# A new order of work in the slots of an attention layer, with softmax row sums taken by ScalarE's accumulator

## The edit

On TensorE both halves of the Q and K chain come first in a slot, then scores, transposes, V chain and output chains, and the product with V last. Six of the eight V chains ahead of slot 0 move into slots 1 to 6. ScalarE has a new order, and starts the first normalization of a tile three slots ahead of its transposes. The exponentials write the row sums through `accum_out`; VectorE's sum is gone. The second normalization goes from ScalarE to GpSimd, in four pieces. The shifts of the other engines, the mask's place and its copy (now issued by GpSimd) follow.

```diff
 # sync
-                        if k == 15:
-                            sy.wait_ge(s_mask, 2)
...
-                    for m in range(4):
-                        store_v(m)
-                        load_v(m)
+                    store_v(0)
+                    load_v(0)
                     for n in range(LAST):
+                        if n in (3, 5, 7):
+                            store_v((n - 1) // 2)
+                            load_v((n - 1) // 2)
 # gpsimd
+                    def apply2(m, q):
+                        part = slice(256 * q, 256 * (q + 1))
+                        g.tensor_scalar(xn2[m % 2][:, part], xt[m % XBUF][:, part],
+                                        mv2[m % 2][:, 0:1], rs2[:], ALU.subtract, ALU.mult
+                                        ).then_inc(s_xn2, 1)
...
-                        m = tile_at(n, -16)
-                        if m is not None and m >= 4:
+                        m = 4 if n == 1 else tile_at(n, -18)
+                        if m is not None:
                             norm1(m)
...
+                        for q in range(4):
+                            m = tile_at(n, 11 + q)
+                            if m is not None:
+                                apply2(m, q)
 # tensor
+            def v_work(n):
+                b, i = divmod(n, 8)
+                if 1 <= n <= 6:
+                    return (n + 1) // 2, (n + 1) % 2
+                if 1 <= b <= NB - 2 and i % 2 == 0:
+                    return 2 * (b + 1) + i // 4, i // 2 % 2
+                return None
...
+                    t.wait_ge(s_castd, 16)
+                    v_chain(0, 0)
                     t.wait_ge(s_castd, 20)
-                    for m in range(4):
-                        v_chain(m, 0)
-                        v_chain(m, 1)
+                    v_chain(0, 1)
...
+                        if ahead:
+                            chain(u, w, c, 0, (b + 1) % 2)
+                            chain(u, w, c + 1, 1, (b + 1) % 2)
                         if n < NS:
                             scores(n)
                         m = tile_at(n, -14)
-                        if m is not None and m >= 4:
+                        if m is not None:
                             transposes(m)
-                        if ahead:
-                            chain(u, w, c, 0, (b + 1) % 2)
-                        if 0 <= n - 3 < NS:
-                            values(n - 3)
-                        if ahead:
-                            chain(u, w, c + 1, 1, (b + 1) % 2)
-                        if ahead and i % 2 == 0:
-                            v_chain(2 * (b + 1) + i // 4, i // 2 % 2)
+                        work = v_work(n)
+                        if work is not None:
+                            v_chain(*work)
                         for half, shift in ((1, 9), (0, 7)):
                             m = tile_at(n, shift)
                             if m is not None:
                                 out_chain(m, half)
+                        if 0 <= n - 3 < NS:
+                            values(n - 3)
 # scalar: now evict_o, evict_v, apply1, evict_qk, exponentials
+                        k = n - 4
+                        if 0 <= k < NS:
+                            a.wait_ge(s_pv, k + 1)
...
+                            evict_o(k, 0)
+                            evict_o(k, 1)
+                        work = v_work(n - 1)
+                        if work is not None:
+                            evict_v(*work)
+                        m = 4 if n == 1 else tile_at(n, -17)
+                        if m is not None:
+                            apply1(m)
+                        if 1 <= b <= NB - 2:
...
+                            evict_qk(16 + 8 * (b - 1) + i, (qb, kb)[i % 2], i // 2 * 2,
+                                     (b + 1) % 2, 2)
                         if n < NS:
                             a.wait_ge(s_max, n + 1)
+                            if n >= 2:
+                                a.wait_ge(s_rc, n - 1)
                             if n >= 3:
                                 a.wait_ge(s_sc, n - 2)
                             for q in range(4):
                                 ins = a.activation(ee[n % 3][:, q * 128:(q + 1) * 128],
                                                    pS[n % 2][:, q * 128:(q + 1) * 128],
                                                    AF.Exp, bias=nm[n % 4][:, q:q + 1],
-                                                   scale=1.0)
+                                                   scale=1.0,
+                                                   accum_out=sm[n % 2][:, q:q + 1])
                             ins.then_inc(s_exp, 1)
...
 # vector: now reciprocal, transpose, row maxima, then the rest
                         k = n - 1
                         if 0 <= k < NS:
                             v.wait_ge(s_exp, k + 1)
-                            v.tensor_reduce(
-                                sm[k % 2][:].rearrange("p (g c) -> p g c", c=1),
-                                ee[k % 3][:].rearrange("p (g c) -> p g c", g=4),
-                                AX.X, ALU.add).then_inc(s_sum, 1)
-                            v.wait_ge(s_sum, k + 1)
                             v.reciprocal(rc[k % 4][:], sm[k % 2][:]).then_inc(s_rc, 1)
...
-                        m = tile_at(n, -14)
+                        m = tile_at(n, -13)
                         if m is not None and m >= 4:
                             evict_t(m)
-                        m = tile_at(n, -17)
-                        if m is not None and m >= 5:
+                        m = 4 if n == 0 else tile_at(n, -19)
+                        if m is not None:
                             stats1(m)
```

More of the change, by code:

```diff
@@ L85, in build_program @@
         s_rs1 = sem("s_rs1")
-        s_rs2 = sem("s_rs2")
         s_xn = sem("s_xn")
@@ L98, in build_program @@
         s_exp = sem("s_exp")
-        s_sum = sem("s_sum")
         s_rc = sem("s_rc")
@@ L151, in build_program @@
             rs1 = [sb(f"rs1_{i}", [128, 1], F32) for i in range(2)]
-            rs2 = [sb(f"rs2_{i}", [128, 1], F32) for i in range(2)]
+            rs2 = sb("rs2", [128, 1], F32)
             nr1 = [sb(f"nr1_{i}", [128, 1], F32) for i in range(2)]
-            nr2 = [sb(f"nr2_{i}", [128, 1], F32) for i in range(2)]
             pS = [e_(nc.psum_tensor(f"pS{i}", [128, 512], F32)) for i in range(2)]
@@ L188, in load_x @@
                             sy.wait_ge(s_x1s[m % XBUF], 16 * (m // XBUF))
-                            sy.wait_ge(s_xn2, m - XBUF + 1)
+                            sy.wait_ge(s_xn2, 4 * (m - XBUF + 1))
                         sy.dma_start(xt[m % XBUF][:], x_in[m * 128:(m + 1) * 128, :]
@@ L261, in _ @@
                                          ).then_inc(s_x1s[m % XBUF], 16)
-                        m = tile_at(n, 13)
+                        m = tile_at(n, 15)
                         if m is not None:
-                            sy.wait_ge(s_xn2, m + 1)
+                            sy.wait_ge(s_xn2, 4 * (m + 1))
                             if m >= 2:
@@ L301, in norm2 @@
                         g.wait_ge(s_st2, m + 1)
+                        chained(g.tensor_scalar(ve2[:], mv2[m % 2][:, 1:2], EPS, None, ALU.add))
+                        chained(g.tensor_tensor(rs2[:], ve2[:], nhalf[:], ALU.pow))
                         if m >= 2:
-                            g.wait_ge(s_xn2, m - 1)
-                        rstd(mv2[m % 2], ve2, rs2[m % 2], nr2[m % 2]).then_inc(s_rs2, 1)
+                            g.wait_ge(s_x2s[m % 2], 16 * (m // 2))
+                    def apply2(m, q):
[3 more added lines that the diff above has]
+                                        ).then_inc(s_xn2, 1)
                     def cast_weight(i):
@@ L321, in _ @@
                     g.memset(vg[:], 0.0).then_inc(s_const, 1)
+                    g.wait_ge(s_mask, 2)
+                    for t_ in (qb, kb):
+                        g.dma_start(cols(t_, 8, 64, 8192, 1024, [[1024, 7], [1, 1024]]),
+                                    cols(t_, 8, 64, 8192, 0, [[0, 7], [1, 1024]])
+                                    ).then_inc(s_mrow, 16)
                     g.wait_ge(s_castd, 18)
@@ L528, in apply1 @@
                                      ).then_inc(s_xn, 1)
[L530 to L536, removed]
                     for m in range(4):
@@ L546, in _ @@
                         evict_qk(8 + u, kb, u, 0, 1)
-                    for m in range(4):
-                        evict_v(m, 0)
-                        evict_v(m, 1)
+                    evict_v(0, 0)
+                    evict_v(0, 1)
                     for n in range(LAST):
                         b, i = divmod(n, 8)
-                        ahead = 1 <= b <= NB - 2
+                        k = n - 4
+                        if 0 <= k < NS:
+                            a.wait_ge(s_pv, k + 1)
+                            if k % 4 == 0 and k >= 8:
```

(55 more changed lines are left out.)

## The computation

```python
x = x + attn(layernorm(x))
x = x + ffn(layernorm(x))        # x: (4, 8192, 1024)

def attn(x):                     # 16 heads of 64
    Q, K, V = x @ Wq.T, x @ Wk.T, x @ Wv.T
    scores = einsum('bshd,bstd->bsht', Q, K) / 8     # 16 x 16 for each token
    out = einsum('bsht,bstd->bshd', softmax(scores), V)
    return out @ Wfc.T

def ffn(x):                      # hidden size 3072, weights are integers / 127
    return (silu(x @ wg.T) * (x @ wu.T)) @ wd.T
```

## The kernel as it stood

| what | value |
|---|---|
| time, median of 3 runs (lowest to highest) | 1732.75 us (1732.06 to 1734.5) |
| the profiled execution: its time, its span | 1731.73 us, 1730.1 us |
| spans and mean TensorE clock of the cores | 1686.0 us at 0.977 (core 4) to 1730.1 us at 0.954 (core 1) |
| busy over the span: PE, DVE, ACT, POOL | 1585.9, 619.9, 607.5, 247.8 us |
| 300 to 500 us, slots with projections: PE, DVE, ACT, POOL busy | 177.2, 130.5, 149.5, 80.0 us, clock 0.92 |
| of that, second normalization on ACT (L534) | 12.4 us |
| 780 to 1730 us, feed-forward: PE busy | 946.3 us of 950, clock 1.00 |

### One profiled run, no edit

How to read it: one execution, slowest core, us unless ns; L and a number is a source line. 1 busy time by engine, 2 the same in 40 slices (tenths; PEclk the granted TensorE clock), 3 DMA queues, 4 the chain that set the end, 5 groups by cost and what they waited for, 6 DMA issues and landing times.

```text
span 1730.1 us, 25923 instructions; the slowest of 8 cores (1686.0 to 1730.1 us)
## 1 busy us (share of the span) xinstructions
PE 1585.9 (92%) x8832; PEld 842.9 (49%) x8832; DVE 619.9 (36%) x1079; ACT 607.5 (35%) x1350; POOL 247.8 (14%) x405
## 2 busy tenths in 40 slices
PE   6578888888888897399999999999999999999999
PEld 3256666666665664144444444444444444444444
DVE  4276666666666667221111111121111121111121
ACT  5367777777777777211011010010010110110110
POOL 2144433344432323100000000000000000000000
PEclk9979989999999998699999999999999999999999
DMA  9847787778843323495210300300300300300101
GB/s 263 192 106 145 139 147 137 137 149 144 146 97 89 74 64 85 134 321 129 84 38 6 116 1 13 109 1 23 100 1 25 97 1 37 85 1 37 61 1 49
DMA packets 205632, 155.01 MB, mean 90 GB/s; under 512 B 170960, under 2 KB 170960, under 8 KB 204352
## 3 DMA queue, kind: packets, MB, share of 16 engines
q1 hardware_dynamic: 202624, 132.37, 28.4%
q0 software_dynamic: 2880, 20.98, 8.8%
HBM read 115.34 MB, written 69.21 MB: 107 GB/s over the span
## 4 chain that ended last, share of the span: by engine, by line
PE 58%; SPq 0%; DMA 0%; DVE 0%; issue 0%; DVEq 0%
PE pG L767 19%; PE pU L775 19%; PE pD L790 19%; SPq L720 0%; DMA wus<-d_wu 0%; DVE xy L823 0%; SPq L734 0%; DVEq L822 0%
## 5 line engine op out<-in xcount | busy, mean ns | idle before, releaser
L804 ACT ACTIVATE sg<-pG 128x512 bf16<-128x512 f32 x192 | 114.6, 597 | 835.1 <-PE pG L767 835.1
L767 PE MATMUL pG<-x2T,wgs 128*128 128x512 bf16 x1536 | 364.5, 380 | 23.0 <-DMA wus<-d_wu 23.0
L775 PE MATMUL pU<-x2T,wus 128*128 128x512 bf16 x1536 | 363.6, 380 | 0.0
L790 PE MATMUL pD<-wds,hT 128*128 128x512 bf16 x1536 | 332.8, 379 | 0.0
L816 DVE TENSOR_TENSOR hT<-sg,pU 128x512 bf16<-128x512 bf16 x192 | 132.1, 688 | 554.7 <-PE pU L775 554.7
L767 PEld LDWEIGHTS pG<-x2T,wgs 128*128 128x128 bf16 x1536 | 150.5, 98 | 205.4 <-issue 25.1
L775 PEld LDWEIGHTS pU<-x2T,wus 128*128 128x128 bf16 x1536 | 150.6, 98 | 182.1 <-issue 1.6
L790 PEld LDWEIGHTS pD<-wds,hT 128*128 128x128 bf16 x1536 | 150.3, 98 | 181.2
L331 POOL TENSOR_TENSOR aa<-ee,rc 128x512 bf16<-128x512 bf16 x128 | 132.4, 1035 | 373.9 <-DVE rc L665 373.9
L558 ACT ACTIVATE ee<-pS,nm 128x128 bf16<-128x128 f32 x512 | 146.0, 369 | 69.5 <-DVE nm L653 68.8
L653 DVE TENSOR_REDUCE nm<-pS 128x4 f32<-128x512 f32 x128 | 88.2, 690 | 178.6 <-PE pS L420 177.3
(11 more groups left out here) (49 smaller groups left out, 949.6 us busy)
## 6 DMA issues: line engine op xcount, KB each, us to landing
xt<-x SPq DMA_DIRECT2D x32, 512.0 KB, 6.6
d_x<-xt SPq DMA_DIRECT2D x32, 512.0 KB, 4.5
xy<-d_x SPq DMA_DIRECT2D x32, 512.0 KB, 7.2
y<-xy SPq DMA_DIRECT2D x32, 512.0 KB, 2.6
d_v<-vn SPq DMA_DIRECT2D x64, 128.0 KB, 3.4
vg<-d_v SPq DMA_DIRECT2D x32, 256.0 KB, 7.3
d_xn<-xn SPq DMA_DIRECT2D x32, 256.0 KB, 5.3
d_wg<-wg POOLq DMA_DIRECT2D x24, 256.0 KB, 6.4
```

Source lines behind the costliest of these rows:

```text
L767: mm = t.matmul(pG[h % 2][:], wg[:, h * 1024 + j * 128:h * 1024 + (j + 1) * 128], x2T[s % 2][:, j * 512:(j + 1) * 512], start=(j == 0), st ...
L775: mm = t.matmul(pU[h % 2][:], wu[:, h * 1024 + j * 128:h * 1024 + (j + 1) * 128], x2T[s % 2][:, j * 512:(j + 1) * 512], start=(j == 0), st ...
L790: mm = t.matmul(pD[k % 4][:], hT[:, h * 512 + tb * 128:h * 512 + (tb + 1) * 128], wd[:, h * 1024 + half * 512: h * 1024 + (half + 1) * 512 ...
L804: a.activation(sg[i % 2][:], pG[i % 2][:], AF.Silu, bias=0.0, scale=DEQ).then_inc(s_sl, 1)
```

## Timing with the edit

The edit saved 6.2% of the run time.

| | before | after |
|---|---|---|
| time, median | 1732.4 us (1730.13 to 1734.5, 4 runs) | 1626.11 us (1621.94 to 1629.0, 4 runs) |
| ratio, 95% interval | | 0.9385 [0.9361, 0.9409] |
| span shown (core 1 in both) | 1730.1 us | 1627.5 us |
| scores of slot 0, slot 8, slot 120 start at | 81.39, 104.21, 666.98 us | 57.56, 92.99, 556.74 us |
| first matmul of the feed-forward part | 729.18 us | 626.71 us |

The kernel is 106 us faster. The starts in the table cut the two profiled spans into pieces. Up to the scores of slot 8 it is 11.2 us ahead. Slots 8 to 119 take 463.8 us instead of 562.8, 99.0 us less. The last slots and the weight load behind them take 7.8 us more (70.0 instead of 62.2). The feed-forward part takes 1000.8 instead of 1000.9 us. Together that is 102.5 us, and the spans differ by 102.6. So the gain is in slots 8 to 119.

A forecast was written before the change was run, and what follows sets the result against it. After the change ScalarE was to bound the projection slots at 4.3 us each, with the second part unchanged at 1,000 us. 1732.75 - 82 (slots) - 7 (start and end) = about 1644 us, range 1598 to 1700 us.

The forecast's parts named there:

- the main cause: Slots 8 to 119: the transposes' 51.7 us wait for the normalized tile should go, and most of the clock loss.
- The clock loss behind the waits: Slots 8 to 119: lower clock after each tile wait, mean granted clock 0.92, lengthens following chains; most should go.
- 3.93 us for TensorE alone: Projection slots: TensorE's need per slot at full clock without a wait, 1.15 us less, about 113 us in 98 slots.
- the exponentials with an accumulator: ScalarE, per slot: four exponentials without overlap take 1.8 to 1.9 us instead of 1.14, giving ScalarE 4.2 us.
- the 4.3 forecast: Projection slots: ScalarE with handovers sets 4.3 us per slot, 0.78 us less than before, 82 us in all.
- 105 slots of 5.08 us: Slots 8 to 119: the slot count and the old time per slot used for the 82 us gain.
- the 7 us forecast: Start, block 0 and last slots: net gain of 7 us from earlier V chains less longer exponentials.
- 17 to 20 us saved by six V chains: Ahead of slot 0: six of eight V chains move into block 0, saving 17 to 20 us there.
- 11 us lost in block 0 and the last slots: Block 0 and last slots run by latency; the longer exponential costs about 0.7 us in each of 16 slots.

## Afterwards

### Why the prediction was right on the main cause and too cautious on ScalarE

The forecast was 1644 us, range 1598 to 1700; measured were 1626.11 us.

**The main cause of the gain is that TensorE's transposes no longer wait for the normalized tile.** In the kernel before, ScalarE normalized a tile one slot ahead of its transposes, last in its list, and the transposes stood right behind the scores. In slots 8 to 119 TensorE waited 55.3 us for it, in 26 places (the trace's waits between 104 and 667 us), and lost nearly as much again to the lower clock behind the waits. The prediction named both. With the tile's first normalization two slots earlier, and nothing else of the change, the kernel took 1643.05 us instead of 1732.46: 89 of the 106 us. The kernel after is 17 us faster still. Between the two profiled spans, 15.4 us apart, 13.0 are slot 8's earlier start and 8.5 come in slots 8 to 119, less 6.2 us lost behind them.

**The clock loss behind the waits was real, and nearly as large as the waits.** At 3.92 us a slot, the 112 slots from 8 to 119 take 439 us, and 26 sets of transposes at some 0.45 us add 12: 451 us. (The prediction's 3.93 us for TensorE alone was read from a slot without transposes; with them it is 4.03.) Before, these slots took 562.8 us, 112 more. Waits make 63 of them (55.3 for the tile, 7.7 for the K projection at block starts), so some 49 us are matmuls at the lower clock: eight projection matmuls took 1.91 us behind a wait of 2.17 us and 1.04 us elsewhere. After, the slots took 463.8 us, 13 more than 451, of which 12.7 are TensorE's waits for attention outputs that ScalarE had still to copy, with a granted clock of 1.00 in 100 to 500 us against 0.91 to 0.92 before. The Trainium skill, in "TensorE: Matmul & The Clock Gate", section "What's actually happening", has two levels, 1.2 and 2.4 GHz, set by how busy the engine has been; the 1.91 us behind the wait, against 1.04 elsewhere, agree with that.

**The step that failed is the size of one term: the exponentials with an accumulator.** They were put at 1.8 to 1.9 us for four, without overlap, so that ScalarE would need 4.2 us per slot and set the pace at 4.3; no row stood behind this. Measured are 1.50 us for the four and their reads (396.01 to 397.51 us in the timeline after), against 1.14 before: an exponential starts every 0.34 us though it lasts 0.37, so overlap stayed, and the read adds 0.09 us each. ScalarE was busy 181.1 us in the 47 slots between 300 and 500 us, 3.85 us per slot, less than TensorE's 4.04 (189.9 us busy in the same slots). TensorE kept the pace: 463.8 / 112 = 4.14 us per slot instead of the 4.3 forecast, and the slots gave back 99 us instead of 82. The forecast had counted 105 slots of 5.08 us where there are 112 of 5.02 on average; with these, 4.3 us would have given back 81, so that slip cost nothing.

**The accumulator was part of the reasoning on cost, and is no main source of the gain.** With the sums on VectorE again the new kernel took 1632.49 us, with an interval of the ratio (0.9393 to 0.9441) that overlaps that of the kernel after (0.9361 to 0.9409); put alone into the kernel before, the accumulator made it slower, 1743.02 us, as the tile came later still (waits of 2.9 us instead of 2.15).

**The start and the end came out near the 7 us forecast by luck: the pieces were larger, and one had another cause.** The forecast had 17 to 20 us saved by six V chains moved from ahead of slot 0 into block 0 (the first eight slots), and 11 us lost in block 0 and the last slots to longer exponentials, 0.7 us in each of 16. Slot 0 started 23.8 us earlier; 22.8 of these are the V chains, since with all eight ahead of slot 0 again it started at 80.35 us instead of 57.56, and the new kernel took 1641.05 us. Block 0 took 12.6 us longer and the end 7.8: 3.4 us net. The longer exponentials do not explain that loss: with the sums on VectorE again and no accumulator, block 0 and the end took 105.3 us together, against 105.4 with it. Of the 12.6 us, 4.4 are the V chains (block 0 takes 31.0 us without them) and 1.8 the projections that now run ahead of the scores of slot 8. The rest is only partly seen: one wait of 4.07 us of the transposes for tile 4 stands in it, where the kernel before waited 1.88 and 2.49 us for its first two tiles. Why the end is longer stays open.

**One thing the forecast missed:** the rest of the change would have removed the wait without the earlier tile. With ScalarE normalizing in its old slot, at the end of the new list, the new kernel took 1631.09 us. That the projections placed ahead of scores and transposes do this is likely, but they were not tried alone. The new order also takes away a wait of the scores at block starts, 17.0 us in the run with the early tile alone, but slots 8 to 119 gained only 8.5 us over that run (463.8 against 472.3), because the new kernel has 14.5 us of its own in eleven slots in which GpSimd, which took over the second normalization, waits for a store and holds up the softmax. With that normalization on ScalarE again these slots were gone, but TensorE waited 12.7 us for ScalarE in 24 places instead, and the kernel took 1627.46 us, the same time.

### What to carry to other kernels

When an engine that sets the pace waits for a short operation of another, look at where that operation stands in the other's list before counting its load: ScalarE had idle time here and was still 2.2 us late every fourth slot. Produce early, or give the consumer other work ahead of the wait; here either the earlier tile or the rest of the change was nearly enough. A wait of TensorE can cost more than its length when the clock falls behind it: nearly twice here, but not in every run. Check that in the durations of the matmuls that follow.

### What the runs showed of the hardware that was not expected

- Reading ScalarE's accumulator is an instruction of its own of 202 ns, but it overlaps: it moved the start of the next 128x128 exponential from about 0.26 us (1.14 us for four, the last one lasting 0.37) to 0.34 us. The Trainium skill, in "ScalarE: Activation LUTs", section "Rules for kernel authors", budgets about 0.3 us per instruction and 0.83 ns per element. An estimate from it is 0.41 us for one of 128; back to back, both pitches here are below that.
- Waits did not all cost clock. In the run with the early tile alone, the 13 waits of 1.3 us left most of their slots at 5.3 us, which is 3.92 us and about the wait; the wait of 2.17 us shown from the kernel before made its slot 1.8 us longer beyond the wait. Nor does the length of the wait alone decide: with the accumulator put alone into the kernel before, the waits of 2.9 us were followed in 11 of 26 places by projections at full speed (1.04 us for eight) and in most others by 1.91 us, with the same wait of 2.93 us ahead. What decides between them is not shown.
- A quarter of a tile (128x256, f32 to bf16) with one subtraction and one multiplication took GpSimd 1.23 us, 4.9 us per tile; ScalarE did the whole tile in 1.24 us.
- GpSimd's longest wait for a store, 7.5 us up to 400.04 us, had to do with the queue that issues it: in the kernel after, that store was issued only at 395.72 us, since the issue of the two V stores ahead of it took 11.89 us, and that of the x store 8.80 us.

```profile
374.78 11.89 SPq L205 DMA_DIRECT2D d_v<-vn  x2
386.77 8.80 SPq L262 DMA_DIRECT2D d_x<-xt  x1
395.72 0.34 SPq L269 DMA_DIRECT2D d_xn<-xn  x1
```
